# An attention kernel: earlier q/k loads, split inverse sums, and a projection whose factors TensorE spreads

### What does this kernel compute?

```python
tp = (jax.nn.silu(time_emb) @ Wt + bt)[:, None, :]
shift_msa, scale_msa, gate_msa, shift_mlp, scale_mlp, gate_mlp = jnp.split(tp, 6, axis=-1)
h = layernorm(x, g1, be1)
h = h * (1.0 + scale_msa) + shift_msa
q, k, v = ...                          # h @ Wqkv + bqkv, 16 heads of 32
attn = jnp.einsum('blhd,bmhd->bhlm', q, k) * scale
attn = jax.nn.softmax(attn, axis=-1)
out = jnp.einsum('bhlm,bmhd->blhd', attn, v).reshape(B, L, D)
x = x + gate_msa * (out @ Wproj + bproj)
h = layernorm(x, g2, be2)
h = h * (1.0 + scale_mlp) + shift_mlp
x = x + gate_mlp * (jax.nn.gelu(h @ W1 + b1, approximate=False) @ W2 + b2)
```

### Which lines change?

In the attention, q and k of the next pair are loaded two parts a step in steps 1, 2 and 3. VectorE inverts the sums at step 13 instead of 9, behind the turn of the maxima at step 11, into a tile of its own (rec), and GpSimd splits the inverse into high and low (inv), which are both stored; z_d gets a leading dimension of 2. In the projection, the two parts of z are loaded once as a tile of 32 rows (zt), and TensorE spreads them over 128 rows by a product with a constant matrix of zeros and ones (heads). VectorE multiplies by the result in PSUM, in quarters of a chunk; ScalarE takes high parts and GpSimd low parts by the quarter. TensorE has two banks for the turns instead of three, the first two turns of a chunk lie inside the projection of the next, and each quarter is waited for by itself. Declarations are left out of the diff.

```diff
@@ -938,8 +938,8 @@
         FINISH = 4
-        LOADS = [1, 2, 3, 5, 6, 7]
-        INVERT = 9
+        LOADS = [1, 1, 2, 2, 3, 3]
+        INVERT = 13
         ident = keep["ident"]
@@ -1089,6 +1090,8 @@
                 sp.wait_ge(exp_done, turns_of[n] + 1)
+                if n >= 1:
+                    sp.wait_ge(rec_ready, n)
                 for c in range(4):
@@ -1098,7 +1101,7 @@
                 for h in range(2):
-                    sp.dma_start(z_v[g // 2, h, g % 2, half], packed[h * 64:(h + 1) * 64, :]).then_inc(z_kept, 16)
+                    sp.dma_start(z_v[g // 2, h, g % 2, half], raw(inv[h * 64:(h + 1) * 64])).then_inc(z_kept, 16)
@@ -1111,27 +1114,30 @@
+            sp.dma_start(keep["p_heads"][:], io["heads"]).then_inc(weights_early, 16)
...
+                if n >= 2:
+                    keep_inverted(n - 2)
...
-                    keep_inverted(n - 1)
...
-                if n == 2 * NG - 2:
+                else:
...
-                    load_output(sp, io, 0, keep["p_of"], keep["p_zr"], first_o, first_z)
+                    load_output(sp, io, 0, keep["p_of"], keep["p_zt"], first_o, first_z)
...
+            keep_inverted(2 * NG - 2)
...
-            sp.wait_ge(weights_early, 16 * (DC + B + 1))
+            sp.wait_ge(weights_early, 16 * (DC + B + 2))
...
-            sp.wait_ge(first_z, 16 * DC)
+            sp.wait_ge(first_z, 16)
@@ -1150,6 +1156,15 @@
                 nc.gpsimd.dma_start(gathered[i][:], prob[step % PR][:], accum_op=ALU.add).then_inc(sent[i], 16)
+            def split(n):
+                pool.wait_ge(rec_ready, n + 1)
+                if n >= 1:
+                    pool.wait_ge(z_kept, 32 * n)
+                nc.gpsimd.tensor_copy(inv[:, 0, :], rec[:]).then_inc(inv_hi, 1)
+                pool.wait_ge(inv_hi, n + 1)
+                nc.gpsimd.tensor_tensor(inv[:, 1, :], rec[:], inv[:, 0, :], ALU.subtract).then_inc(inverted, 1)
@@ -1170,6 +1185,9 @@
                             send(n, *SENT_BEHIND[ADDED[i]])
+                    if n >= 1:
+                        split(n - 1)
+            split(2 * NG - 1)
@@ -1211,13 +1229,17 @@
-                if step in LOADS:
-                    load_part(act, g + 1, LOADS.index(step))
+                for i in range(6):
+                    if step == LOADS[i]:
+                        load_part(act, g + 1, i)
...
+                if g == 1:
+                    act.wait_ge(weights_early, 16 * (DC + B + 2))
+                    nc.scalar.activation(keep["p_heads_r"][:], keep["p_heads"][:], ACT.Identity)
@@ -1261,8 +1283,8 @@
                 if n >= 1:
-                    dve.wait_ge(z_kept, 32 * n)
-                nc.vector.reciprocal(packed[:], packed[:]).then_inc(inverted, 1)
+                    dve.wait_ge(inverted, n)
+                nc.vector.reciprocal(rec[:], packed[:]).then_inc(rec_ready, 1)
@@ -1380,12 +1402,11 @@
-def load_output(sp, io, i, of, zr, o_loaded, z_loaded):
+def load_output(sp, io, i, of, zt, o_loaded, z_loaded):
...
-    for c in range(DC):
-        sp.dma_start(zr[:, c, :], io["z_d"][c * HPC:(c + 1) * HPC, at].unsqueeze(1).to_broadcast([HPC, HD, 512])).then_inc(z_loaded, 16)
+    sp.dma_start(raw(zt[:]), io["z_d"].rearrange("w h n -> (w h) n")[:, at]).then_inc(z_loaded, 16)
@@ -1410,7 +1432,8 @@
-        pT = [m.ps(f"pT{i}") for i in range(3)]
+        pT = [m.ps(f"pT{i}") for i in range(2)]
+        pz = m.ps("pz")
@@ -1444,7 +1468,8 @@
                 if i + 2 < NCH:
-                    sp.wait_ge(o_lo, DC + i)
+                    sp.wait_ge(o_lo, DC * (i + 1))
+                    sp.wait_ge(z_done, DC * (i + 1))
                     load_o(i + 2, s)
@@ -1471,12 +1496,12 @@
-            def high(i, s):
-                act.wait_ge(o_scaled, DC + i)
-                if at_least(i, 2):
+            def high(i, s, c):
+                act.wait_ge(o_scaled, i * DC + c + 1)
+                if c == 0 and i >= 2:
                     act.wait_ge(p_done, i * 4 - 4)
-                nc.scalar.activation(os_[s][:, 0], of[s][:], ACT.Identity).then_inc(o_hi, 1)
+                nc.scalar.activation(os_[s][:, 0, c, :], of[s][:, c, :], ACT.Identity).then_inc(o_hi, 1)
@@ -1490,60 +1515,53 @@
-            high(1, 1)
+            def turned(i, c):
+                act.wait_ge(tr_done, i * 4 + c + 1)
+                if i >= 1:
+                    act.wait_ge(h_stored[c], i * 16)
+                a, b = modA[:, 1, i * DC + c:i * DC + c + 1], modB[:, 1, i * DC + c:i * DC + c + 1]
+                nc.scalar.activation(ht[c][:], pT[c % 2][:], ACT.Identity, bias=b, scale=a).then_inc(h_ready, 1)
+            for c in range(DC):
+                high(1, 1, c)
-            def body(i, s):
+            for i in range(NCH):
+                s = i % 2
...
-                    if c == 0 and before(i, NCH - 2):
-                        high(i + 2, s)
-                    if c == 1 and i == 1:
-                        high_late()
+                    if i + 2 < NCH:
+                        high(i + 2, s, c)
+                    if i >= 1 and c < 2:
+                        store(i - 1, c + 2)
...
-                        store(i, c - 2)
-                    elif at_least(i, 1):
-                        store(i - 1, c + 2)
-                    act.wait_ge(tr_done, i * 4 + c + 1)
-                    if at_least(i, 1):
-                        act.wait_ge(h_stored[c], i * 16)
-                    a, b = modA[:, 1, bass.ds(i * DC + c, 1)], modB[:, 1, bass.ds(i * DC + c, 1)]
-                    nc.scalar.activation(ht[c][:], pT[(i * 4 + c) % 3][:], ACT.Identity, bias=b, scale=a).then_inc(h_ready, 1)
-                if before(i, NCH - 1):
+                        turned(i, c - 2)
+                if i == 1:
+                    high_late()
+                for c in range(2, DC):
+                    store(i, c - 2)
+                    turned(i, c)
+                if i + 1 < NCH:
...
-            for i in range(NCH):
-                body(i, i % 2)
...
-            def scale(i, s):
-                loads = (i + s) // 2
-                pool.wait_ge(o_loaded[s], loads * 16)
-                pool.wait_ge(z_loaded[s], loads * DC * 16)
-                nc.gpsimd.tensor_tensor(of[s][:], of[s][:], zr[s][:], ALU.mult).then_inc(o_scaled, 1)
-            def low(i, s):
-                pool.wait_ge(o_hi, DC + i)
-                nc.gpsimd.tensor_tensor(os_[s][:, 1], of[s][:], os_[s][:, 0], ALU.subtract).then_inc(o_lo, 1)
+            def low(i, s, c):
+                pool.wait_ge(o_hi, i * DC + c + 1)
+                nc.gpsimd.tensor_tensor(os_[s][:, 1, c, :], of[s][:, c, :], os_[s][:, 0, c, :], ALU.subtract).then_inc(o_lo, 1)
...
-                nc.gpsimd.tensor_tensor(of[0][:, c, :], of[0][:, c, :], zr[0][:, c, :], ALU.mult).then_inc(o_scaled, 1)
-            for c in range(DC):
-                pool.wait_ge(o_hi, c + 1)
-                nc.gpsimd.tensor_tensor(os_[0][:, 1, c, :], of[0][:, c, :], os_[0][:, 0, c, :], ALU.subtract).then_inc(o_lo, 1)
-            scale(1, 1)
+                low(0, 0, c)
...
-                if before(i, NCH - 1):
-                    low(i + 1, 1 - s)
-                if before(i, NCH - 2):
-                    scale(i + 2, s)
+                if i + 1 < NCH:
+                    for c in range(DC):
+                        low(i + 1, 1 - s, c)
@@ -1555,6 +1573,15 @@
         def _(dve):
+            def scale(i, s, c, factor):
+                if c == 0 and i >= 1:
+                    dve.wait_ge(o_loaded[s], (i + s) // 2 * 16)
+                dve.wait_ge(z_done, i * DC + c + 1)
+                nc.vector.tensor_tensor(of[s][:, c, :], of[s][:, c, :], factor[:], ALU.mult).then_inc(o_scaled, 1)
+            for c in range(DC):
+                scale(0, 0, c, pp[c])
             for c in range(DC):
@@ -1580,6 +1607,8 @@
                     nc.vector.tensor_tensor(row, pp[nt][:], xr[s][:, nt, :], ALU.add).then_inc(x2_ready, 1)
+                    if i + 1 < NCH:
+                        scale(i + 1, 1 - s, nt, pz)
                     dve.wait_ge(x2_ready, n + 1)
@@ -1604,14 +1633,26 @@
         def _(pe):
+            def inverse(i, s, c, out):
+                if c == 0 and i >= 1:
+                    pe.wait_ge(z_loaded[s], (i + s) // 2 * 16)
+                if i >= 2 or c and i == 1:
+                    pe.wait_ge(o_scaled, i * DC + c)
+                nc.tensor.matmul(out[:], heads[:, c, :], zt[s][:], start=True, stop=True).then_inc(z_done, 1)
             def first():
+                for c in range(DC):
+                    inverse(0, 0, c, pp[c])
                 for n, (k, w) in enumerate(PASSES):
...
                                 pe.wait_ge(w_hi, c + 1)
+                            if n == 0 and c == 0:
+                                pe.wait_ge(o_scaled, nt + 1)
                             if nt == 0 and n == 1:
@@ -1623,34 +1664,43 @@
                             nc.tensor.matmul(pp[nt][:], ones2[:], bias2[:, 0, :], start=False, stop=True).then_inc(p_done, 1)
```

(55 more changed lines are left out.)

### Where does the old version spend its time?

How to read it: one execution, slowest core, us unless ns; L and a number is a source line. 1 busy time by engine, 2 the same in 40 slices (tenths; PEclk the granted TensorE clock), 3 DMA queues, 4 the chain that set the end, 5 groups by cost and what they waited for, 6 DMA issues and landing times. The chain is left out here.

```text
span 3509.9 us, 45330 instructions
## 1 busy us (share of the span) xinstructions
PE 3286.3 (94%) x16948; PEld 2206.0 (63%) x16948; DVE 1991.6 (57%) x3416; ACT 1548.6 (44%) x2793; POOL 1576.2 (45%) x592
## 2 busy tenths in 40 slices
PE   7899969998999999999999999999978599999999
PEld 5788857775555555555555555555435488888887
DVE  2588864446877777677777777777523332222222
ACT  0111124431665666666666666666643332222222
POOL 1233320000677777677777777777865200000000
PEclk9999979996999999999999999999989799999999
DMA  5122234435567566686676676666656531111100
GB/s 186 54 93 93 92 116 162 168 150 144 141 148 184 140 151 165 138 185 154 139 169 164 150 183 150 147 164 152 152 154 237 192 106 39 39 40 39 39 33 25
DMA packets 198544, 454.23 MB, mean 129 GB/s; under 512 B 61759, under 2 KB 83519, under 8 KB 167638
## 3 DMA queue, kind: packets, MB, share of 16 engines
q1 hardware_dynamic: 139702, 257.76, 22.4%
q0 software_dynamic: 18432, 134.23, 18.8%
q10 hardware_dynamic: 40224, 59.78, 6.8%
HBM read 165.19 MB, written 84.18 MB: 71 GB/s over the span
## 5 line engine op out<-in xcount | busy, mean ns | idle before, releaser
L1244 DVE TENSOR_REDUCE att_mx<-att_pM 128x1 f32<-128x512 f32 x2048 | 1251.5, 679 | 328.1 <-PE att_pM L1302 326.8
L1229 ACT ACTIVATE att_prob<-att_pS 128x512 f32<-128x512 f32 x2048 | 1049.6, 619 | 492.7 <-PE att_pS L1349 490.1
L1170 POOL TENSOR_TENSOR att_acc<-att_acc,att_prob 128x2048 f32<-128x2048 f32 x224 | 1036.8, 4629 | 235.4 <-ACT att_prob L1229 224.3
L1302 PE MATMUL att_pM<-att_ks,att_qs 96*128 96x512 f32 x2048 | 848.8, 423 | 56.1 <-DMA att_ks<-qk_d 55.9
L1349 PE MATMUL att_pS<-att_qs,att_ks 98*128 98x512 f32 x2048 | 855.0, 419 | 2.3 <-ACT att_prob L1229 2.1
L1349 PEld LDWEIGHTS att_pS<-att_qs,att_ks 98*128 98x128 f32 x2048 | 391.1, 191 | 345.0 <-issue 217.7
L1317 PE MATMUL att_pO<-att_prob,att_V 128*32 128x512 f32 x4096 | 518.1, 625 | 0.0
L1302 PEld LDWEIGHTS att_pM<-att_ks,att_qs 96*128 96x128 f32 x2048 | 405.1, 198 | 166.9 <-DMA att_ks<-qk_d 62.2
L1802 DVE TENSOR_TENSOR mlp_us<-mlp_tu,mlp_us 128x512 fp32r<-128x512 f32 x128 | 89.6, 700 | 536.0 <-ACT mlp_us L1775 536.0
L1845 PE MATMUL mlp_pu<-mlp_hs,mlp_W 128*128 128x512 f32 x1536 | 371.0, 391 | 19.3 <-DVE mlp_W L1794 19.3
L1864 PE MATMUL mlp_pa<-mlp_W,mlp_us 128*128 128x512 f32 x1536 | 368.8, 389 | 0.0
(11 more groups left out here) (201 smaller groups left out, 2851.8 us busy)
## 6 DMA issues: line engine op xcount, KB each, us to landing
att_gathered<-att_prob POOLq DMA_DIRECT2D x128, 1024.0 KB, 7.8
att_gathered<-att_prob SPq DMA_DIRECT2D x64, 1024.0 KB, 6.7
qk_d<-qkv_qs SPq DMA_DIRECT2D x64, 512.0 KB, 2.7
att_qs<-qk_d ACTq DMA_DIRECT2D x42, 512.0 KB, 5.0
att_ks<-qk_d ACTq DMA_DIRECT2D x42, 512.0 KB, 11.1
gat_xT<-in_xT SPq DMA_DIRECT2D x32, 256.0 KB, 3.1
gat_xrow<-in_x SPq DMA_DIRECT2D x32, 256.0 KB, 2.9
x_d<-gat_x SPq DMA_DIRECT2D x32, 256.0 KB, 2.1
```

The costliest lines, as they stand in the source:

```text
L1170: nc.gpsimd.tensor_tensor(acc[half][:], old[:], new[:], ALU.add).then_inc(added, 1)
L1229: nc.scalar.activation(prob[step % PR][:, c, :], pS[at % 3][:], ACT.Exp, scale=SCALE).then_inc(exp_done, 1)
L1244: nc.vector.tensor_reduce(mx[:, q // 4, q % 4:q % 4 + 1], bank(at)[:], AX.X, ALU.max).then_inc(m_read, 1)
L1302: nc.tensor.matmul(bank(at)[:], qs[k][0:KD, h, (half * 8 + t) * P:(half * 8 + t + 1) * P], ks[k][0:KD, h, mc * 512:(mc + 1) * 512], start= ...
```

### How fast was the old version?

| | us |
| --- | --- |
| median of 3 runs | 3493.21 (3490.82 to 3498.06) |
| profiled execution, its own time | 3511.72 |
| its span in the trace | 3509.9 |
| busy in the span: TensorE matmuls | 3286.3 |
| VectorE | 1991.6 |
| GpSimd | 1576.2 |
| ScalarE | 1548.6 |
| attention, in the span | about 820 to 2596 |
| projection, in the span | about 2599 to 2783 |

### Faster or slower?

New time over old: 0.9754, so faster.

The changed kernel takes 3408.44 us (median of 4, 3407.55 to 3409.04), against 3494.58 us before (median of 4, 3490.82 to 3498.06): a ratio of 0.9754, 95% interval 0.9737 to 0.977. The profiled execution fell from a span of 3509.9 us to 3405.7 us. That is 104 us, more than the 86 us of the medians, because the kernel before varies from one execution to the next, and its profiled one (3511.72 us) was the longest of it on record.

What follows compares the result with a forecast made beforehand. TensorE was taken to bound the attention. From 3493 us, 73 us less in the attention, 1 us more for the inversion at its end and 7 us less in the projection gave 3414 us, between 3385 and 3446 us.

Steps and rivals of the forecast that it cites:

- The forecast for this part: Attention: 43 us of waits on the k load plus 30 us of slow clock, 73 us less.
- 43 us of waits on k: Attention: TensorE's 42.9 us in 14 waits on the k load were expected to go with the early loads.
- about 30 us of clock behind them: Attention: slow clock around each k wait, estimated at 2 to 2.5 us lost beyond the wait, 14 times.
- TensorE's one large wait: Attention: the only large wait claimed for TensorE was on the k load, once for each later pair of heads, 42.9 us.
- the inversion small and off its path: Attention: the inversion was called small and off TensorE's path, adding about 1 us at the very end.
- The forecast was 7 us less: Projection: some 16 us of waits and slow clock back, less 9 us of new matmuls, about 7 us less.
- 16 us of waits and clock back: Projection: some 16 us regained from waits on GpSimd's low parts (25.5 us), waits ahead of the turns (10.4 us) and slow clock.
- 9 us of new matmuls: Projection: TensorE gets 32 more matmuls at 0.28 us each, about 9 us.
- holds up chunk 3: Projection: the late half of W keeps GpSimd busy ahead of chunk 3, whose wait of some 10 us stays.
- The last turn of a chunk waits for ScalarE: Projection: with two turn banks the last turn waits while ScalarE first does the high part, about 2 us a chunk.
- the end of the attention: Very end of the attention: the inversion adds about 1 us there.

### Why was the prediction right?

The forecast was 3414 us, faster, with 3385 to 3446 us as the range. Measured were 3408.44 us, 86 us less than the 3494.58 us before, for a forecast of 79 us.

**The main cause.** All loads of q and k for the next pair of heads are now issued in steps 1 to 3 of a pair, ahead of the sends of prob; before, the three loads of k ran beside the sends and came late for the maxima. With that edit alone the kernel before fell from 3491.39 to 3418.27 us, 73 us of the 86. Moving the same paired loads into the stretch of the sends made the changed kernel 251 us slower (3659.67 us), so it is their place and not their pairing.

The forecast for this part was 73 us too, all of it for k. That the two agree so closely is in part luck: in the changed kernel the old load steps alone cost 58 us (3466.35 us). The edit also cured a second wait that the forecast had not counted, on VectorE (below). How the 73 us divide between the two in the kernel before was not measured by itself.

The Trainium skill ("DMA: Bandwidth & Descriptors", "Issuing engines are not separate DMA queues") says that transfers issued by ScalarE, SyncE and GpSimd all run on the same 16 DMA engines and interleave. The trace agrees: with the loads late, on ScalarE's queue, the packed sums of SyncE's queue landed 22 us after their issue at 1000.34 us, with a DMA share of 1.03; with the early loads alone, issued at 1001.42 us, they were there when VectorE came to them at 1014.37 us.

**Idle time and clock.** The forecast split the gain into 43 us of waits on k and about 30 us of clock behind them. In the trace of the kernel before with the early loads alone, TensorE was busy 40.5 us less with the same matmuls, and 49.8 us of its waits were gone, out of 93.2 us. The trace before shows how: its window with the wait had a granted clock of 0.64, which mixes the two levels, 1.00 (2.4 GHz) and 0.50 (1.2 GHz). Windows of 2 us show them apart (TensorE busy with its matmuls, granted clock, DMA share, GB/s), behind a stop of 1.56 us that ended at 1130.01 us:

```profile
1130.00:1132.00 2.00, 1.99 (x6) 0.75 0.88 183
1132.00:1134.00 2.00, 2.00 (x6) 0.50 1.35 293
...
1138.00:1140.00 2.00, 2.00 (x13) 1.00 1.03 213
```

TensorE had stood idle before the drops, and the clock came back while it was at work again. The Trainium skill ("TensorE: Matmul & The Clock Gate", "What's actually happening") says the same of the two levels: throttled is the default, and activity releases it. So the mechanism was right. The clock's share between these two traces was 40 us for a forecast of 30, of a gain of 93 us and not 73, as the profiled execution before was a long one; in a median execution it stays open.

**What the forecast missed in the attention.** It called the wait on k TensorE's one large wait, and the inversion small and off its path. By TensorE's own rows that is so (6.9 us behind VectorE). But VectorE waited 95.7 us in 14 times at the inversion of step 9 for sums that landed late, in the same stretch. The early loads cured that too: with them alone that wait is gone from the steady part, and moving the inversion back to step 9 in the changed kernel costs 2 us (3410.24 us). With old load steps and the inversion at step 13 the changed kernel takes 3466.35 us. With the inversion at step 9 as well it takes 3584.53 us, since VectorE is then held 13.5 us a time and TensorE waits 102.3 us for its maxima.

**A new order that would have hurt.** Most of that last step is not the inversion's place. The change also stores an older inverse ahead of packing the new sums. With old loads and the inversion at step 9, putting the packing first again took the time from 3584.53 to 3472.28 us, and TensorE's wait for its maxima from 102.3 to 4.0 us. So late loads and an early inversion cost TensorE little by themselves, as the forecast held; it takes the new order as well to put the inversion on its path. The forecast did not price this; with the early loads it stays unseen (at most the 2 us), as the sums land in time.

**The projection.** The forecast was 7 us less: 16 us of waits and clock back, 9 us of new matmuls. The changed kernel is 10 us faster than the kernel before with the early loads (3408.44 against 3418.27 us; not measured side by side, and the 2 us of the inversion are in it). By the traces, the stretch from the last sums to the last turn is 9.7 us shorter (188.9 us with the early loads alone, 179.2 after; in the trace before it was 191.8 with the same projection). With the old load steps, the old place of the inversion and the packing first, the new kernel is 14 us faster than the one before, between 7 and 22. So by the traces the forecast of 7 us was a little low; the times of whole kernels do not exclude it. By terms:

- GpSimd's work on the late half of W (the weights for chunks 4 to 7) holds up chunk 3, as forecast, but for less: 5.1 us and then three times 0.4 us, not 10. TensorE's waits on low parts fell from 25.5 to 6.4 us in all. The low parts now follow in quarters, so three of the four waits are short. TensorE's timeline after (start, length, idle before):

```profile
2571.67 2.09 PE L1690 MATMUL prj_pp<-prj_W,prj_os 128*128 128x512 f32 x8
2578.89 0.80 PE L1690 MATMUL prj_pp<-prj_W,prj_os 128*128 128x512 f32 x1 [5.13 <-POOL prj_os L1555]
2580.12 0.80 PE L1690 MATMUL prj_pp<-prj_W,prj_os 128*128 128x512 f32 x1 [0.43 <-POOL prj_os L1555]
...
2584.44 5.49 PE L1690 MATMUL prj_pp<-prj_W,prj_os 128*128 128x512 f32 x12
...
2590.56 2.99 PE L1690 MATMUL prj_pp<-prj_W,prj_os 128*128 128x512 f32 x12
```

  After that wait the twelve matmuls take 5.49 us instead of 2.99: the clock again.

- The new matmuls that spread z take a little more than the 9 us of the forecast: 28 of them at 0.33 us from one start to the next (2543.09 to 2543.42 us) and 2.0 us for the first four, about 11 us.

- The last turn of a chunk waits for ScalarE, as forecast, 1.45 us instead of 2 (9.1 us in 7 waits):

```profile
2551.01 1.09 PE L1676 MATMUL prj_pT<-keep_ident,prj_xn 128*128 128x128 f32 x8
2553.55 0.66 PE L1676 MATMUL prj_pT<-keep_ident,prj_xn 128*128 128x128 f32 x4 [1.45 <-ACT prj_ht L1524]
```

- The start of the projection is later: the first product of W comes 13.7 us after the last sums (2513.60 - 2499.95), for 11.2 us before (2602.57 - 2591.40), 2.5 us more. Of these, 0.8 us are the end of the attention, where the forecast had 1 (from the last sums to the first work of the projection 8.8 us, for 8.0 before). The other 1.7 us, which the forecast had not, come in the projection, where VectorE first multiplies by z and only then scales W.

No step pointed the wrong way. What the forecast did not see was the second wait, hidden on another engine, with the same cure, and the new order; what it sized a little too low, by the traces, was the gain of the projection.

### What carries over to other kernels?

When a wait for a load recurs once a period, look at the DMA share in the windows ahead of it: an idle stretch before the busy one is where the load belongs, and a short wait on TensorE is worth more than its length, since the clock falls behind it. By the traces, 14 waits of at most 4.1 us on k (35.1 us) made the span 62.6 us longer (3468.3 against 3405.7 us), 1.8 times their length; 13 waits of up to 17.1 us (203.5 us) made it 252.3 us longer (3658.0 us), 1.2 times. Look also at the waits of engines that feed TensorE in the same stretch: VectorE's late inversion, which cost TensorE 4.0 us with the packing first, cost it 102.3 us with a store put ahead of the packing. Put small transfers that someone waits for ahead of stores that nobody waits for.

### What did the runs show of the hardware that was not expected?

- A queue position of 2 us can be worth 10 us of landing. Four transfers of 2 KB, issued by SyncE behind a store of two times 8 KB while the DMA engines were full, landed 28 us after their first issue; ahead of that store it was 20 us (1001.04 to 1021.39 us). Why the delay is that much larger than the shift was not tried.
- A transfer of 512 KB landed in a median of 5.0 us ahead of the sends, 11.1 us beside them, and 20.5 us where all six loads of a pair ran beside them.
- The kernels differ in how much they vary. The kernel before ranged over 3474.25 to 3506.24 us in ten executions, and the changed kernel with the old load steps over 3454.01 to 3470.12 us in seven. Three kernels without a wait on k stayed within 1.5 us (changed kernel), 1.9 us (inversion at step 9) and 6.2 us (early loads alone), each in four executions; the one with the late paired loads stayed within 7.6 us in spite of its long waits. That the waits on late loads make the time vary is a guess that these numbers suggest and do not show.
